# Another engine waits for the last store: GpSimd instead of SyncE, behind the block

**Profile.** The page is one execution under the profiler, slowest core; times in us unless marked ns, Lnnn a source line. Parts: engine busy times, 40 slices in busy tenths (PEclk is TensorE's granted clock), DMA queues, the critical chain, the costliest instruction groups (busy, mean ns, idle before and its releaser), DMA issues.

```text
span 68.6 us, 1753 instructions
## 1 busy us (share of the span) xinstructions
PE 65.4 (95%) x599; PEld 60.9 (89%) x599; DVE 30.1 (44%) x54; ACT 26.7 (39%) x47; POOL 10.1 (15%) x12
## 2 busy tenths in 40 slices
PE   5998899999999999999999999999999999999980
PEld 2231899999999999999999999999999999999970
DVE  0006988776877571541532514505415325202040
ACT  2406899988866662303303213123033033031100
POOL 1000004999993000000000000000000000000000
PEclk9999999999999999999999999999999999999999
DMA  0999999997000000102102022022021020120222
GB/s 0 246 416 426 425 422 435 435 396 315 14 0 10 0 0 0 70 6 76 56 30 76 0 76 76 0 83 79 0 76 53 23 81 13 69 81 0 76 76 76
DMA packets 3609, 8.23 MB, mean 120 GB/s; under 512 B 402, under 2 KB 2578, under 8 KB 3346
## 3 DMA queue, kind: packets, MB, share of 16 engines
q1 hardware_dynamic: 3600, 8.13, 30.9%
q10 hardware_dynamic: 2, 0.00, 0.0%
HBM read 6.03 MB, written 2.10 MB: 118 GB/s over the span
## 4 chain that ended last, share of the span: by engine, by line
PE 94%; DVE 2%; issue 0%
PE up_ps L267 42%; PE low_ps L277 40%; PE low_ps L234 5%; PE up_ps L243 2%; DVE w L171 2%; PE up_ps L251 2%; PE low_ps L251 2%; PE up_ps L277 1%; DVE out_sb L224 0%; PE wi_ps L243 0%; PE wi_ps L251 0%
## 5 line engine op out<-in xcount | busy, mean ns | idle before, releaser
L150 ACT ACTIVATE hidden<-up_ps 128x512 f32<-128x512 f32 x32 | 19.0, 597 | 32.3 <-PE up_ps L267 32.2
L277 PE MATMUL low_ps<-w,hidden 128*128 x248 | 30.1, 275 | 0.0
L267 PE MATMUL up_ps<-xt_rest,row_w 128*128 128x128 f32 x240 | 29.2, 275 | 0.0
L277 PEld LDWEIGHTS low_ps<-w,hidden 128*128 128x128 f32 x248 | 28.9, 192 | 0.0
L267 PEld LDWEIGHTS up_ps<-xt_rest,row_w 128*128 128x128 f32 x240 | 28.0, 192 | 0.0
L178 DVE SCALAR_TENSOR_TENSOR row_w<-w,wi_ps 128x512 f32<-128x512 f32 x28 | 19.1, 684 | 3.9 <-PE up_ps L267 2.5
L198 DVE TENSOR_TENSOR out_sb<-low_ps,x_sb 128x256 f32<-128x256 f32 x15 | 6.4, 425 | 25.9 <-PE low_ps L277 25.9
L129 POOL TENSOR_TENSOR w<-w_raw,wo_sb 128x512 f32<-128x512 f32 x8 | 9.9, 1282 | 10.8 <-DVE row_w L178 10.8
L234 PE MATMUL low_ps<-const-bfloat16-1.0 128*128 128x512 bf16 x7 | 3.1, 624 | 0.8 <-PEq L355 0.8
L171 DVE COPY w<-up_ps 128x512 f32<-128x512 f32 x1 | 0.7, 692 | 5.7 <-PE wi_ps L243 5.7
L178 DVE SCALAR_TENSOR_TENSOR row_w<-w,next_sb 128x512 f32<-128x512 f32 (+1 forms) x5 | 2.8, 584 | 0.4
(11 more groups left out here) (22 smaller groups left out, 14.2 us busy)
## 6 DMA issues: line engine op xcount, KB each, us to landing
x_sb<-x SPq DMA_DIRECT2D x2, 1024.0 KB, 13.5
xt_rest<-xt SPq DMA_DIRECT2D x2, 960.0 KB, 8.3
out<-out_sb SPq DMA_DIRECT2D x15, 128.0 KB, 1.7
next_sb<-wi_rows_down SPq DMA_DIRECT2D x1, 704.0 KB, 5.5
mixed_sb<-up_down SPq DMA_DIRECT2D x1, 640.0 KB, 4.3
up_sb<-up SPq DMA_DIRECT2D x1, 320.0 KB, 3.2
wo_sb<-wo_t SPq DMA_DIRECT2D x1, 256.0 KB, 7.5
out<-out_sb SPq DMA_DIRECT2D x2, 64.0 KB, 1.5
```

Of the source, the lines that this page charges most:

```text
L150: act.activation(hidden[:, j, :, :].rearrange("p c t -> p (c t)"), up_ps[j % SLOTS][:, :], ACT.Relu).then_inc(hidden_made, 1)
L267: product = pe.matmul(up_ps[j % SLOTS][:, c * S:(c + 1) * S], row_w1[:, j % SLOTS, c * 128:(c + 1) * 128], xt(j), start=True, stop=True)
L277: product = pe.matmul(into, hidden[:, j, c, :], w2[:, bass.ds(experts[j], 1), c, :].rearrange("p e d -> p (e d)"), start=(c == 0), stop=(c ...
```

**Old kernel.**

| what | value |
|---|---|
| median of 3 runs | 69.96 us |
| profiled execution, its own time | 69.9 us |
| its span, first to last instruction | 68.6 us |
| TensorE matmul busy | 65.4 us (95%) |
| VectorE / ScalarE / GpSimd busy | 30.1 / 26.7 / 10.1 us |
| chain that ended last | TensorE 94%, VectorE 2% |

**Computes.**

```python
hidden_i  = einsum('bsd,fd->bsf', x, wi)                       # F = 512
hidden_i += ALPHA * common low-rank (rank 16) + expert low-rank (rank 16, by expert_ids[b])
hidden_i  = relu(hidden_i)
hidden_o  = einsum('bsf,df->bsd', hidden_i, wo)
hidden_o += ALPHA * common low-rank + expert low-rank
return x + hidden_o
```

**Modification.** The one wait behind the block, for the semaphore of the last output buffer, is given to GpSimd's instruction stream and taken out of SyncE's. The semaphore, its value, the stores and everything within the block stay.

```diff
-        def wait_for_last_store(sp):
-            sp.wait_ge(stored[(OUT_PAIRS - 1) % OUT_BUFS], 16 * (OUT_PAIRS // OUT_BUFS + 1))
-
-        wait_for_last_store(nc.sync)
+        def wait_for_last_store(pool):
+            pool.wait_ge(stored[(OUT_PAIRS - 1) % OUT_BUFS], 16 * (OUT_PAIRS // OUT_BUFS + 1))
+
+        wait_for_last_store(nc.gpsimd)
```

**Effect.** Run time went up by 0.87%.

With the change the kernel takes 70.56 us (median of 8 executions, 70.41 to 71.25) against 70.25 us of the kernel before on the same chip (69.8 to 70.47). The ratio is 1.0087, with a 95% interval of 1.0056 to 1.0119: slower, by 0.4 to 0.8 us. The ratio is not the quotient of the two medians, which is 1.0044; the 8 executions of either kernel lie 0.7 to 0.8 us apart, so their medians are a coarse measure.

What follows compares the result with a forecast made beforehand. TensorE's products bound the kernel to 67.02 us, then the last store's landing. Landing 0.0 us, release up to +0.1 us and an unknown for closing work gave no change: likeliest 69.95 us, range 69.5 to 70.3.

Steps and rivals of the forecast that it cites:

- no change: Whole kernel: the time stays within 1% of the kernel before, chance 0.76.
- TensorE's products up to the last addition: Up to the last addition's end at 67.02 us: these products bound the kernel and the change doesn't touch them.
- the store is issued and lands as before: Last 64 KB store at the kernel's end: SyncE issues it at the same moment, landing unmoved, 0.0 us.
- GpSimd gets to its wait in time: End of the block: GpSimd, long idle, reaches its wait at about 67.9 us, with 0.7 us of slack.
- The release of GpSimd: After the last store lands: GpSimd is slower to go than SyncE, costing up to +0.1 us.
- closing work behind the span: Between span's end and measured time (1.3 us): engines' own closing work may differ, either way, a few tenths at most.
- strongest counter-case: Behind the span: SyncE's closing work is the longer, starts 0.7 us earlier, time falls to 69.3 us; faster by over 1%: 0.13.

**Why the prediction was wrong.**

The prediction was 69.95 us and no change, with a range of 69.5 to 70.3; it was 70.56 us, 0.9% slower. A slowdown under 1% lies within what it called "no change", but that is luck: the effect is real, the sum of the prediction had nothing for it, and the time lies above the range.

**The main cause.** Behind each engine's last instruction lies a stretch to the end of the execution, here called its closing work, which no row of the profile shows, and GpSimd's takes 0.56 us longer than SyncE's. The measured time less the span (the rest, for short) is 1.30 us when SyncE is released last and 1.86 us when GpSimd is. Giving GpSimd the same wait in addition to SyncE's left it at 1.83 us, and the kernel 0.9% slower, so SyncE's getting away early is neither gain nor loss; a wait of GpSimd that was fulfilled at once left it at 1.29 us and the time unchanged, so the instruction itself costs nothing. With SyncE waiting last and GpSimd busy until 0.2 us ahead of it, the rest was 1.65 us, which is 1.86 less 0.2, and the profiled execution ended 1.84 us behind GpSimd's last wait, as that of the changed kernel did to 0.01 us: the closings run side by side, and the execution ends with the one that is through last. 0.56 us of about 70.1 us is 0.8%, within the measured interval of 0.6 to 1.2%.

**What was right.** That TensorE's products up to the last addition are untouched, that the store is issued and lands as before, and that GpSimd gets to its wait in time: from the last addition to the end of the span it was 1.585 us before and 1.594 us after.

**The release of GpSimd, put at up to +0.1 us.** It was under 0.01 us: where both engines waited for the same landing, the trace has GpSimd's wait 7 ns behind SyncE's (68.889 and 68.882 us). The estimate came from GpSimd's start 0.14 us behind VectorE's end early in the kernel; that is the start of an arithmetic instruction with a further wait ahead of it, and says little of a bare wait.

**The term that failed: closing work behind the span, "a few tenths of a microsecond at most", either way.** It was the whole effect, +0.56 us. The prediction named the mechanism, with SyncE's work running under the 0.7 us wait and GpSimd's running behind it, but took its size and its sign for open and so set it to nothing. It also put its strongest counter-case on the wrong side: a longer closing of SyncE, with 69.3 us. Part of this was to be had from the numbers before: GpSimd's closing had begun by about 67.9 us and was hidden by the 0.7 us of SyncE's wait, so it could be longer than SyncE's by up to 0.7 us and not show. A term of which the profile shows nothing should have widened the range by that 0.7 us on the slow side, from 69.95 to 70.65 us, which holds the result.

The Trainium skill, in "Runtime: NRT & Kernel Launch", section "The ~15µs preamble/postamble breakdown", puts a barrier of about 1.5 us that waits for all engines, and a reset of 51 semaphores by each engine of about 1.5 us, behind the kernel. The 1.30 to 1.86 us measured here are too short to hold both. A barrier that directly followed the last instruction, counted only the last arrival and alone set the end would have made GpSimd's being busy until 0.2 us ahead of SyncE cost nothing; the 1.65 us rule that out. They don't rule out a hand-over through all engines in which GpSimd's signal has a longer way to the end than SyncE's.

So what the closing work consists of stays open: whether it is instructions of each engine or its place in such a hand-over, and whether a part of the 1.30 us is common to all engines or lies ahead of the first instruction, the traces don't show; the runs give differences between engines only. TensorE as the one that waits was not tried.

**What to carry to other kernels.**

Let SyncE be the engine that is released last: of the four tried in this kernel, the execution ended soonest behind it (1.30 us; VectorE 1.41, ScalarE 1.71, GpSimd 1.86). An engine with a longer closing must be through earlier by the difference, here GpSimd by 0.56 us, or it sets the end although the trace shows it idle. A change at the end of a kernel is judged by the measured time less the span of each execution, which stayed within 0.15 us in every kernel here (0.1 of it is the rounding of the spans) where the time itself moves by 0.6 to 1.0.

**What was unexpected of the hardware.**

That the engines differ in how far the end of the execution lies behind their last instruction, by as much as 0.56 us, and that these stretches run side by side. An addition of GpSimd at the end of the kernel took 0.45 us for 128 columns and 0.72 us for 256, where the eight of 512 columns took 1.28 us on average: about 0.2 us of each don't go by columns (0.45 less the 0.27 us that the second 128 columns added).
